# The causal mask in a two-layer attention kernel: a matmul into the scores, or a combined add and reduction on VectorE

## The chip, the cores and the metric

One core of a Trainium2 chip runs the whole program in one launch. The metric is device time in microseconds (us), as a median over runs. TensorE (PE) multiplies into PSUM, VectorE (DVE) and ScalarE (ACT) read and write PSUM and SBUF, GpSimd (POOL) works in SBUF, and SyncE (SP) issues DMAs. Each engine takes its own instructions strictly in the order in which they are written; engines wait for each other by semaphores.

## What is computed

The input is x of 32 rows x 256 positions x 128 features, fp32. The first layer is causal attention with 16 heads of 64 and a rotation of q and k; the second is a small attention over the 32 rows and a mixture of 8 experts. The change lies in the first:

```
proj = x @ W_in.T + b_in                      # x is layer-normed
q, k, v = ...;  q = _rope(q, sin, cos);  k = _rope(k, sin, cos)
att = jnp.einsum('bhqd,bhkd->bhqk', q, k) * scale
mask = jnp.tril(jnp.ones((t, t), dtype=bool))
att = jnp.where(mask[None, None], att, -inf)
att = jax.nn.softmax(att, axis=-1)
y = jnp.einsum('bhqk,bhkd->bhqd', att, v)     # then @ W_out.T + b_out, layer norm, residual
```

## The kernel before

The first layer (`attention_part`) takes most of 1,150 us of the span, the second (`second_part`, about 735 us) is the same in both kernels.

The first layer goes row by row (32 rows), and in each row head pair by head pair: 8 pairs, so 8 steps (0 to 7) a row. It is a pipeline written out by hand: in step u of row b each engine works on other pairs, and the queues hold this order:

- **TensorE**, in `step` (line 606): `mask_scores` for pair u+1 (line 565: identity times mask, two bf16 matmuls of 256 columns, one per head, which seed the PSUM scores with 0 or -1e30), `weigh_values` for pair u-2 (602), `score` for pair u+1 (578, adds q times k on top of the seed), `turn_probs` for pair u-1 (589, six transposes), a side job, and `project_qk` for the next row (534). Side jobs (SIDE_JOB, line 195) are v0, v1, out0, out1, v2, v3, xT and none in steps 0 to 7.
- **VectorE** (line 486): `turn` (437, rotation products out of `qk_p`, two instructions), in steps 3 and 4 `add_bias` (459), in step 7 `low_half_x` (425), `invert_sums` (454), `maxima` for pair u+1 (446), and then in step 2 `normalise`, in step 4 `normalise_end` and `finish`, in step 6 `finish_end` (475, 481).
- **ScalarE** (line 360): `copy_heads` for pair u-2 (346), in four steps `copy_values` (333), `copy_turned` for pair u-1 (340), `exponentials` for pair u+1 (354, four instructions, each with a read of its sum), and at the end of step 3 and 5 a logarithm and an exponential of two numbers for a layer norm (`root`), in step 6 a copy of x (379).
- **GpSimd**: `add_turned` (286) and `weigh` (293, 296: divide by the sums).

Two buffers tie the steps together. `qk_p` is single: `project_qk` waits for the `turn` before it. `turned_p` is single too, and the heads' output lies in it: `turn_probs` waits until ScalarE has copied the heads of the pair before (`heads_done`), and that copy stands in ScalarE's queue behind the exponentials of the step before. `scores` is double. A pair has two blocks of queries: the later 128 queries against all 256 keys, then the first 128 against 128 keys, so a `scores` bank holds 256 and then 128 columns, one bank per head:

```
BLOCKS = ((0, 0, COLS), (1, COLS, 128))
KEYS = COLS + 128
```

Only columns 128 to 384 of a bank hold key blocks that the mask touches.

Of the kernel before, what the change touches and what calls it, by code (L numbers as in the profile page):

```python
# [92 lines left out]
def attention_part(nc, x, w_qkv, w_out, bias_qk, bias_v, bias_out, turns, identity, masks, x1, second):  # L93
# [4 lines left out]
    with ctx:  # L98
# [19 lines left out]
        ident_h = sb("ident_h", [128, 128], BF16)  # L118
        mask_f = sb("mask_f", [128, 2 * 128])
        mask_sb = sb("mask_sb", [128, 2 * 128], BF16)  # L120
        ones_row = sb("ones_row", [1, 128])
        eps_col = sb("eps_col", [128, 1])
        spacer = sb("spacer", [128, 1])

# [185 lines left out]
        def _(act):  # L310
            for dst, src in ((ident[:, :], identity), (bqk_sb[:, :], bias_qk), (mask_f[:, :], masks), (bv_sb[:, :], bias_v),
                             (bout_sb[:, :], bias_out), (wout_sb[:, :, :], w_out), (turn_sb[:, :, :, :], turns)):
                act.dma_start(dst, src).then_inc(const_loaded, 16)
# [34 lines left out]
            def exponentials(row, u):  # L348

                act.wait_ge(max_done, row.count(PAIRS, u + 1))  # L350
                wait(act, probsT_ready, row.count(PAIRS, u - 3))
                for t, at, keys in BLOCKS:
                    for h in range(2):
                        last = act.activation(probs[u % 4][:, h, at:at + keys], scores[u % 2][:, h, at:at + keys], ACT.Exp,  # L354
                                              bias=neg_max[u % 4][:, t, h:h + 1], accum_out=sums[u % 4][:, t, h:h + 1])
                last.then_inc(exp_done, 1)
# [33 lines left out]
        def _(dve):  # L390
            dve.wait_ge(const_loaded, 16 * 7)
            dve.memset(ones_row[:, :], 1.0)
            dve.memset(eps_col[:, :], EPS)
            dve.tensor_copy(ident_h[:, :], ident[:, :])
            dve.tensor_copy(mask_sb[:, :], mask_f[:, :]).then_inc(const_made, 1)
# [45 lines left out]
            def maxima(row, u):  # L441

                dve.wait_ge(scores_ready, row.count(PAIRS, u + 1))
                wait(dve, exp_done, row.count(PAIRS, u - 3))
                for t, at, keys in BLOCKS:
                    last = dve.tensor_reduce(neg_max[u % 4][:, t, :], scores[u % 2][:, :, at:at + keys], AXIS_X, ALU.max,  # L446
                                             negate=True)
                last.then_inc(max_done, 1)
# [64 lines left out]
        def _(pe):  # L513
# [47 lines left out]
            def mask_scores(row, u):  # L561

                wait(pe, exp_done, row.count(PAIRS, u - 1))
                for h in range(2):
                    pe.matmul(scores[u % 2][:, h, 128:KEYS], ident_h[:, :], mask_sb[:, :], start=True, stop=False,
                              skip_group_check=True)

            def score(row, u):

                wait(pe, max_done, row.count(PAIRS, u - 1))  # L570
                if u % 2 == 0:
                    pe.wait_ge(rotated, row.count(8, u + 2))
                q, k = qk[row.parity][:, Q_SIDE, u, :], qk[row.parity][:, K_SIDE, u, :]
                for t, at, keys in BLOCKS:
                    first = COLS - 128 if t == 0 else 0
                    for h in range(2):
                        of = slice(64 * h, 64 * h + 64)
                        last = pe.matmul(scores[u % 2][:, h, at:at + keys], q[of, first:first + 128], k[of, 0:keys],  # L578
                                         start=False, stop=True, skip_group_check=True)
                last.then_inc(scores_ready, 1)  # L580
# [25 lines left out]
            def step(b):  # L606
                nxt = b + 1
                for u in range(PAIRS):
                    ahead, n = unit(b, u, 1)
                    if ahead.exists():  # L610
                        mask_scores(ahead, n)
# [611 lines left out]
def host_layouts(inputs):  # L1223
# [12 lines left out]
    def one_if(test):  # L1236
# [23 lines left out]
        "masks": np.concatenate([hidden] * 2, axis=1),  # L1260
# [15 lines left out]
```

## Time and profile before

| | |
|---|---|
| Time, median of 3 runs | 1887.74 us (1887.0 to 1888.32) |
| The profiled execution, its own time | 1887.07 us |
| Its span in the trace | 1885.0 us |
| PE busy | 1755.2 us (93%) |
| DVE busy | 1358.8 us (72%) |
| ACT busy | 1152.9 us (61%) |
| POOL busy | 940.9 us (50%) |
| Mean granted TensorE clock | 0.978 of full speed |

The span is the time between the first and the last instruction that the trace holds; 2.07 us lie around it. Busy shares are averages over both layers. A group's busy time merges overlapping instructions; its mean is of single ones, from start to the end of its writes, so two that follow closely overlap by a little under 0.1 us, and the distance from start to start is what an instruction costs its queue.

### The profile page before, as it was taken

Reading aid. Unit: us, or ns where it says so; the run is one execution under the profiler, and the core shown is the slowest. Engines: PE = TensorE matmul, PEld = TensorE weight load, DVE = VectorE, ACT = ScalarE, POOL = GpSimd, SP = SyncE. Lnnn points to the kernel's source line nnn. Section 1 sums busy time; section 2 is a strip of 40 time slices with the busy share of each in tenths; the row PEclk is TensorE's granted clock in tenths of the full one; section 3 lists DMA queues with packets and bytes.
Section 4 is the critical chain, followed back from the end, with each engine's and each line's share of the span. In section 5 each row is a group of like instructions: output and inputs, shape, how many; then the busy total and the mean of one; then the engine's idle time right before and its main releaser. Section 6 shows DMA issues by size and latency. Waiting matters only on the chain. (4 is left out here: it accounts for less than half of the span.)

```text
span 1885.0 us, 50888 instructions
## 1 busy us (share of the span) xinstructions
PE 1755.2 (93%) x17106; PEld 1463.3 (78%) x17106; DVE 1358.8 (72%) x3502; ACT 1152.9 (61%) x3345; POOL 940.9 (50%) x1255
## 2 busy tenths in 40 slices
PE   4999999999999999999999994599999999999997
PEld 3777877877777778778777773488887888888886
DVE  4667677676776676766767753678888888888885
ACT  2777777677677777776776762355554545545552
POOL 1756666666666666666666662134333333433322
PEclk8999999999999999999999996799999999999998
DMA  4323223223222232232232220000000100000000
GB/s 163 76 69 77 74 70 78 67 70 80 65 72 75 69 78 70 70 78 68 69 80 65 73 59 24 19 2 19 18 19 19 35 18 19 18 19 18 18 15 22
DMA packets 104380, 99.78 MB, mean 53 GB/s; under 512 B 20673, under 2 KB 70722, under 8 KB 103874
## 3 DMA queue, kind: packets, MB, share of 16 engines
q1 hardware_dynamic: 103392, 96.79, 20.0%
q8 instruction: 90, 1.47, 0.3%
q10 hardware_dynamic: 866, 1.26, 0.2%
q14 instruction: 32, 0.26, 0.1%
HBM read 22.47 MB, written 8.39 MB: 16 GB/s over the span
## 5 line engine op out<-in xcount | busy, mean ns | idle before, releaser
L437 DVE SCALAR_TENSOR_TENSOR turned_ab<-qk_p,bqk_sb,turn_sb 128x512 f32<-128x512 f32 x512 | 360.4, 745 | 261.5 <-PE qk_p L534 261.1
L286 POOL TENSOR_TENSOR qk<-turned_ab,swapped_b 128x512 f32<-128x512 f32 x256 | 326.2, 1274 | 412.3 <-DMA swapped_b<-turned_ab 350.0
L354 ACT ACTIVATE probs<-scores,neg_max 128x256 f32<-128x256 f32 (+1 forms) x1024 | 414.9, 424 | 5.8 <-DVE neg_max L446 5.7
L340 ACT ACTIVATE probs_T<-turned_p 128x768 f32<-128x768 f32 x256 | 207.9, 812 | 243.7 <-PE turned_p L589 243.7
L446 DVE TENSOR_REDUCE neg_max<-scores 128x2 f32<-128x512 f32 (+1 forms) x512 | 260.5, 550 | 53.2 <-PE scores L578 51.3
L1131 PEld LDWEIGHTS down<-w_sb,mid 128*128 128x128 f32 x2048 | 248.1, 192 | 10.3
L895 ACT ACTIVATE mid<-up 128x512 f32<-128x512 f32 x256 | 149.3, 606 | 168.7 <-PE up L1122 163.6
L1131 PE MATMUL down<-w_sb,mid 128*128 128x128 f32 x2048 | 250.1, 276 | 0.0
L589 PE MATMUL turned_p<-ident,probs 128*128 128x128 f32 x1536 | 222.0, 281 | 26.4 <-ACT heads_T L346 21.2
L534 PE MATMUL qk_p<-x_hl,w_hl 128*128 128x256 f32 x1536 | 234.8, 288 | 6.0 <-DVE turned_ab L437 6.0
L296 POOL TENSOR_SCALAR probs<-probs,inv 128x256 f32<-128x256 f32 x512 | 239.0, 479 | 0.0
L578 PE MATMUL scores<-qk 64*128 64x256 f32 (+1 forms) x2048 | 236.5, 349 | 0.0
L602 PE MATMUL turned_p<-probs_T,v_sb 128*64 128x256 f32 (+1 forms) x2048 | 224.3, 340 | 5.4 <-ACT probs_T L340 5.4
L534 PEld LDWEIGHTS qk_p<-x_hl,w_hl 128*128 128x128 f32 x1536 | 208.5, 190 | 20.1 <-DVE turned_ab L437 8.8
L578 PEld LDWEIGHTS scores<-qk 64*128 64x128 f32 x2048 | 175.9, 186 | 55.7 <-issue 44.0
L354 ACT ACTIVATION_READ_ACCUMULATOR probs<-scores,neg_max 128x1 f32 x1024 | 217.6, 212 | 0.0
L589 PEld LDWEIGHTS turned_p<-ident,probs 128*128 128x128 f32 x1536 | 163.9, 141 | 61.7 <-issue 36.5
L977 DVE SCALAR_TENSOR_TENSOR acc<-down,gates,acc 128x128 f32<-128x128 f32 x512 | 143.0, 342 | 84.5 <-PE down L1131 82.0
L602 PEld LDWEIGHTS turned_p<-probs_T,v_sb 128*64 128x64 f32 x2048 | 124.7, 136 | 99.1 <-issue 39.6
L293 POOL TENSOR_TENSOR probs<-probs,inv 128x256 f32<-128x256 f32 x256 | 157.0, 613 | 25.4 <-DVE inv L454 24.1
L844 POOL TENSOR_TENSOR root<-mv,eps_ct 128x4 f32<-128x4 f32 x48 | 20.4, 425 | 241.1 <-DVE mv L959 241.1
L346 ACT ACTIVATE heads_T<-turned_p 128x256 f32<-128x256 f32 x256 | 99.3, 388 | 63.1 <-PE turned_p L602 59.4
(118 smaller groups left out, 2753.2 us busy)
## 6 DMA issues: line engine op xcount, KB each, us to landing
swapped_b<-turned_ab SPq DMA_DIRECT2D x1024, 64.0 KB, 2.0
x_in<-in_x SPq DMA_DIRECT2D x32, 128.0 KB, 2.2
x_res<-in_x SPq DMA_DIRECT2D x32, 128.0 KB, 2.3
x<-x_new SPq DMA_DIRECT2D x32, 128.0 KB, 1.9
xb<-x SPq DMA_DIRECT2D x16, 256.0 KB, 3.6
xr<-x SPq DMA_DIRECT2D x16, 256.0 KB, 3.1
out<-fin SPq DMA_DIRECT2D x64, 64.0 KB, 1.8
w_sb<-in_w SPq DMA_DIRECT2D x2, 1024.0 KB, 8.1
```

The costliest lines, as they stand in the source:

```text
L286: pool.tensor_tensor(qk[row.parity][:, side, 2 * j:2 * j + 2, :], turned_ab[n % 4][:, 0, :, :], swapped_b[n % 4][:, :, :], ALU.add).then_i ...
L293: pool.tensor_tensor(p[:, :, COLS:KEYS], p[:, :, COLS:KEYS], i[:, 1, :].unsqueeze(2).to_broadcast([128, 2, 128]), ALU.mult)
L296: last = pool.tensor_scalar(p[:, h, 0:COLS], p[:, h, 0:COLS], i[:, 0, h:h + 1], 1.0, ALU.mult, ALU.mult)
L340: act.activation(probs_T[u % 2][:, :], turned_p[:, 0:2 * KEYS], ACT.Copy).then_inc(probsT_copied, 1)
L354: last = act.activation(probs[u % 4][:, h, at:at + keys], scores[u % 2][:, h, at:at + keys], ACT.Exp, bias=neg_max[u % 4][:, t, h:h + 1], ...
L437: last = dve.scalar_tensor_tensor(out=turned_ab[n % 4][:, :, c, :], in0=part, scalar=bqk_sb[:, col:col + 1], in1=turn_sb[:, side, :, :], o ...
L446: last = dve.tensor_reduce(neg_max[u % 4][:, t, :], scores[u % 2][:, :, at:at + keys], AXIS_X, ALU.max, negate=True)
L534: last = pe.matmul(qk_p[:, c * COLS:(c + 1) * COLS], w_hl[:, of_w, at:at + 128], x_hl[row.parity][:, of_x, :], start=c == 0 and i == 0, st ...
L578: last = pe.matmul(scores[u % 2][:, h, at:at + keys], q[of, first:first + 128], k[of, 0:keys], start=False, stop=True, skip_group_check=True)
L589: last = pe.transpose(turned_p[:, h * KEYS + to:h * KEYS + to + 128], probs[u % 4][:, h, of:of + 128], ident[:, :])
L602: last = pe.matmul(heads_p[64 * h:64 * h + 64, first:COLS], v[:, t, f:f + HEAD_DIM], p[:, at:at + COLS - first], start=t == 0, stop=t == 1)
L1131: last = pe.matmul(down[e % 2][:, t * D:(t + 1) * D], mid[e % 2][:, half, 128 * t:128 * t + 128], w2_sb[:, e, half, :], start=half == 0, s ...
```

## The change

Three things go together. `mask_scores` is gone, and `score` writes its products with `start=True` in place of adding to the seed; it waits for the exponentials that last read that buffer. In `maxima`, two reductions (each over both heads) are replaced by four combined instructions, one per head and block: each reads scores and a fp32 mask in SBUF, writes -(score + mask) back over the scores in PSUM, and takes the smallest of them along the row, which is the negated maximum. The exponentials read the scores with `scale=-1.0`. In the hardware loop over rows a one-column memset stands before them.

```diff
-                wait(dve, exp_done, row.count(PAIRS, u - 3))
+                wait_apart(dve, exp_done, row.count(PAIRS, u - 3), spacer_max[:, u % 4:u % 4 + 1])
                 for t, at, keys in BLOCKS:
-                    last = dve.tensor_reduce(neg_max[u % 4][:, t, :], scores[u % 2][:, :, at:at + keys], AXIS_X, ALU.max,
-                                             negate=True)
+                    for h in range(2):
+                        s = scores[u % 2][:, h, at:at + keys]
+                        last = dve.tensor_tensor_reduce(s, s, mask_sb[:, COLS - keys:COLS], -1.0, 3.0e38, ALU.add, ALU.min,
+                                                        neg_max[u % 4][:, t, h:h + 1])
...
-                        last = act.activation(probs[u % 4][:, h, at:at + keys], scores[u % 2][:, h, at:at + keys], ACT.Exp,
+                        last = act.activation(probs[u % 4][:, h, at:at + keys], scores[u % 2][:, h, at:at + keys], ACT.Exp, scale=-1.0,
...
-            def mask_scores(row, u):
+            def score(row, u):
 
                 wait(pe, exp_done, row.count(PAIRS, u - 1))
-                for h in range(2):
-                    pe.matmul(scores[u % 2][:, h, 128:KEYS], ident_h[:, :], mask_sb[:, :], start=True, stop=False,
-                              skip_group_check=True)
-
-            def score(row, u):
-
-                wait(pe, max_done, row.count(PAIRS, u - 1))
...
-                                         start=False, stop=True, skip_group_check=True)
+                                         start=True, stop=True)
...
-                    if ahead.exists():
-                        mask_scores(ahead, n)
...
-        "masks": np.concatenate([hidden] * 2, axis=1),
+        "masks": np.concatenate([0 * hidden, hidden], axis=1),
```

TensorE's queue where step 7 of a row ends and step 0 of the next begins, before (`turned_p` in the 64-wide rows is the heads' part of that tile):

```order
L534 MATMUL qk_p<-x_hl1,w_hl 128x256 x5
L565 MATMUL scores1<-mask_sb,ident_h 128x256 [waits exp_done]
L565 MATMUL scores1<-mask_sb,ident_h 128x256
L602 MATMUL turned_p<-probs_T0,v_sb0 64x256 [waits probsT_copied]
L602 MATMUL turned_p<-probs_T0,v_sb0 64x256
L602 MATMUL turned_p<-probs_T0,v_sb0 64x128 x2
L578 MATMUL scores1<-qk1 128x256 [waits max_done]
```

The same place now (the loop's branch stands between the two steps here):

```order
L534 MATMUL qk_p<-x_hl0,w_hl 128x256 x5
L226 REGISTER_ALU
L226 COMPARE_AND_BRANCH
L595 MATMUL turned_p<-probs_T0,v_sb1 64x256 [waits probsT_copied]
L595 MATMUL turned_p<-probs_T0,v_sb1 64x256
L595 MATMUL turned_p<-probs_T0,v_sb1 64x128 x2
L571 MATMUL scores1<-qk0 128x256 [waits exp_done]
```

The two mask matmuls are gone, the heads' matmuls follow the projection, and the wait for the exponentials stands in front of the scores.

VectorE's queue where step 4 ends and step 5 begins, before:

```order
L90 MEMSET spacer 128x1 [waits out_step]
L469 BN_AGGR mv_out<-stat_out 128x2 x2
L431 REGISTER_ALU
L83 REGISTER_ALU [waits qk_ready]
L437 SCALAR_TENSOR_TENSOR turned_ab0<-qk_p,bqk_sb,turn_sb 128x2x256 [waits rotated,swapped0]
L437 SCALAR_TENSOR_TENSOR turned_ab0<-qk_p,bqk_sb,turn_sb 128x2x256
L454 RECIPROCAL inv1<-sums1 128x4 [waits weighed,exp_done]
L446 TENSOR_REDUCE neg_max2<-scores0 128x2 [waits exp_done,scores_ready]
L446 TENSOR_REDUCE neg_max2<-scores0 128x2
```

And now (ISA is the combined instruction; the second ISA row of each two hands out its extreme):

```order
L435 SCALAR_TENSOR_TENSOR turned_ab0<-qk_p,bqk_sb,turn_sb 128x2x256
L454 RECIPROCAL inv1<-sums1 128x4 [waits weighed,exp_done]
L90 MEMSET spacer_max 128x1 [waits exp_done,scores_ready]
L446 ISA scores0,neg_max2<-scores0,mask_sb 128x256
L446 ISA neg_max2 128x1
L446 ISA scores0,neg_max2<-scores0,mask_sb 128x256
L446 ISA neg_max2 128x1
L446 ISA scores0,neg_max2<-scores0,mask_sb 128x128
L446 ISA neg_max2 128x1
L446 ISA scores0,neg_max2<-scores0,mask_sb 128x128
L446 ISA neg_max2 128x1
```

Nine instructions stand between the reciprocal and the signal to ScalarE, where two stood. The order of everything else is as it was.

## Rows read from the trace of the kernel before

**Rows 1.** Windows view: PE, PEld, DVE, ACT, POOL busy us, PE clock, DMA share, GB/s.

```profile
200.00:400.00 200.00, 196.54 (x1654) 157.71 (x1654) 142.26 (x337) 145.69 (x519) 127.78 (x185) 1.00 0.29 73
```

**Rows 2.** Timeline of PE, steps 1 and 2 (start us, length us, count; idle before).

```profile
703.94 0.39 PE L565 MATMUL scores<-mask_sb,ident_h 128*128 128x256 bf16 x2
704.26 0.87 PE L602 MATMUL turned_p<-probs_T,v_sb 128*64 128x256 f32 x8
705.06 0.92 PE L578 MATMUL scores<-qk 64*128 64x256 f32 x8
705.92 0.87 PE L589 MATMUL turned_p<-ident,probs 128*128 128x128 f32 x6
708.04 0.39 PE L565 MATMUL scores<-mask_sb,ident_h 128*128 128x256 bf16 x2
...
713.23 0.39 PE L565 MATMUL scores<-mask_sb,ident_h 128*128 128x256 bf16 x2
```

**Rows 3.** Timeline of PE: the transposes of steps 5, 6, 7 and 0.

```profile
724.50 0.87 PE L589 MATMUL turned_p<-ident,probs 128*128 128x128 f32 x6
...
728.66 0.85 PE L589 MATMUL turned_p<-ident,probs 128*128 128x128 f32 x6
...
732.66 0.85 PE L589 MATMUL turned_p<-ident,probs 128*128 128x128 f32 x6 [0.33 <-ACT heads_T L346]
...
736.38 0.85 PE L589 MATMUL turned_p<-ident,probs 128*128 128x128 f32 x6 [0.25 <-ACT heads_T L346]
```

**Rows 4.** Timeline of ACT: the first row's start, then step 7.

```profile
44.97 0.47 ACT L354 ACTIVATE probs<-scores,neg_max 128x256 f32<-128x256 f32 x1 [4.59 <-DVE neg_max L446]
...
734.25 0.47 ACT L354 ACTIVATE probs<-scores,neg_max 128x256 f32<-128x256 f32 x1
734.60 0.20 ACT L354 ACTIVATION_READ_ACCUMULATOR probs<-scores,neg_max 128x1 f32 x1
734.69 0.47 ACT L354 ACTIVATE probs<-scores,neg_max 128x256 f32<-128x256 f32 x1
...
735.83 0.40 ACT L346 ACTIVATE heads_T<-turned_p 128x256 f32<-128x256 f32 x1
```

**Rows 5.** Timeline of DVE: the first row's start, step 1, steps 4 to 0.

```profile
43.92 1.01 DVE L446 TENSOR_REDUCE neg_max<-scores 128x2 f32<-128x512 f32 x2
...
704.29 1.41 DVE L437 SCALAR_TENSOR_TENSOR turned_ab<-qk_p,bqk_sb,turn_sb 128x512 f32<-128x512 f32 x2 [1.63 <-PE qk_p L534]
...
706.03 1.02 DVE L446 TENSOR_REDUCE neg_max<-scores 128x2 f32<-128x512 f32 x2 [0.25 <-PE scores L578]
...
721.45 0.78 DVE L419 TENSOR_SCALAR x_norm<-x_in,mv_in,rstd_in 128x128 f32<-128x128 f32 x2
...
722.92 1.41 DVE L437 SCALAR_TENSOR_TENSOR turned_ab<-qk_p,bqk_sb,turn_sb 128x512 f32<-128x512 f32 x2
...
729.65 1.13 DVE L475 TENSOR_SCALAR att<-att,mv_out,rstd_out 128x128 f32<-128x128 f32 x2
...
731.35 1.40 DVE L437 SCALAR_TENSOR_TENSOR turned_ab<-qk_p,bqk_sb,turn_sb 128x512 f32<-128x512 f32 x2
732.67 0.41 DVE L425 TENSOR_TENSOR x_hl<-side_p,x_hl 128x256 fp32r<-128x256 f32 x1
733.00 0.16 DVE L454 RECIPROCAL inv<-sums 128x4 f32<-128x4 f32 x1
...
736.08 0.18 DVE L454 RECIPROCAL inv<-sums 128x4 f32<-128x4 f32 x1 [0.26 <-ACT probs L354]
```

**Rows 6.** Groups by shape (count | busy us, mean ns): PE of 400 to 1000, DVE whole.

```profile
L565 PE MATMUL scores<-mask_sb,ident_h 128*128 128x256 bf16 x278 | 54.6, 278 | 0.0
...
L459 DVE TENSOR_TENSOR att<-side_p,ball_sb 128x128 f32<-128x128 f32 x64 | 18.0, 281 | 18.8 <-PE side_p L544 18.8
L425 DVE TENSOR_TENSOR x_hl<-side_p,x_hl 128x256 fp32r<-128x256 f32 x32 | 13.1, 409 | 1.6 <-ACT x_hl L379 1.6
L90 DVE MEMSET spacer<- 128x1 f32 x52 | 3.1, 59 | 0.0
```

More of the change, by code:

```diff
@@ L117, in attention_part @@
         ident = sb("ident", [128, 128])
-        ident_h = sb("ident_h", [128, 128], BF16)
-        mask_f = sb("mask_f", [128, 2 * 128])
-        mask_sb = sb("mask_sb", [128, 2 * 128], BF16)
+        mask_sb = sb("mask_sb", [128, COLS])
         ones_row = sb("ones_row", [1, 128])
@@ L123, in attention_part @@
         spacer = sb("spacer", [128, 1])
+        spacer_max = sb("spacer_max", [128, 4])
         x_in = [sb(f"x_in{i}", [128, TILES, D]) for i in range(2)]
@@ L310, in _ @@
         def _(act):
-            for dst, src in ((ident[:, :], identity), (bqk_sb[:, :], bias_qk), (mask_f[:, :], masks), (bv_sb[:, :], bias_v),
+            for dst, src in ((ident[:, :], identity), (bqk_sb[:, :], bias_qk), (mask_sb[:, :], masks), (bv_sb[:, :], bias_v),
                              (bout_sb[:, :], bias_out), (wout_sb[:, :, :], w_out), (turn_sb[:, :, :, :], turns)):
@@ L392, in _ @@
             dve.memset(ones_row[:, :], 1.0)
-            dve.memset(eps_col[:, :], EPS)
-            dve.tensor_copy(ident_h[:, :], ident[:, :])
-            dve.tensor_copy(mask_sb[:, :], mask_f[:, :]).then_inc(const_made, 1)
+            dve.memset(eps_col[:, :], EPS).then_inc(const_made, 1)
             dve.wait_ge(bv_product, 1)
```

## The prediction

> **What bounds the kernel now.** I read the windows first, to see which stretch the change touches. In the first layer TensorE is busy 196.5 of 200 us at a granted clock of 1.00, which is its 2.4 GHz level, VectorE 142.3 and ScalarE 145.7 [rows 1]. The second layer stays as it is. So TensorE is nearly full, and VectorE has 58 us of 200 to give. But that is a mean over eight unlike steps, and the order is fixed by hand, so I went on to the timelines and followed one row of x, step by step, by the start of the transposes, which I call P0 to P7.
>
> Step 1 is a plain one [rows 2]: mask at 703.94, heads 0.32 later, scores 0.80 after that, transposes 0.86 after those, the next mask at 708.04. It lasts 4.10 us with no wait: TensorE bounds it. Steps 2 and 3, with the output projection, last 5.19 each (708.04 to 713.23) and are bound by TensorE too. The later ones are not: P5 to P6 is 4.16, P6 to P7 4.00, P7 to P0 3.72, and the last two end in a wait for ScalarE's copy of the heads, 0.33 and 0.25 us [rows 3]. This is a loop through ScalarE: transposes, copy, four exponentials, heads, next transposes. From the first exponential at 734.25 to the heads' copy at 735.83 are 1.58, and the transposes start 0.55 after that, at 736.38: 2.13 from the first exponential to the next transposes [rows 3, 4]. The first exponential in turn starts 1.59 after its transposes (732.66 to 734.25). That makes 3.72, a floor under every step; the layer norm's two small activations at the end of step 5 and the copy of x at the end of step 6 stand in the same loop, and 4.16 and 4.00 less 3.72 give them 0.44 and 0.28. Taking steps 0 and 4, with the same kind of side job, as step 1, a row is 4.10 + 4.10 + 5.19 + 5.19 + 4.10 + 4.16 + 4.00 + 3.72 = 34.56 us, and 32 rows about 1,106.
>
> The maxima have hardly any slack in this: in step 1 they run from 706.03 to 707.05 [rows 5], and the first exponential may start, by its copy, at 705.92 + 1.59 = 707.51. From the end of maxima to exponentials that wait for them are 0.04 (44.93 to 44.97) [rows 4, 5]. Whatever the combined instructions add beyond 0.42 us arrives at the exponentials, and from there at the next transposes.
>
> **What goes from TensorE.** The two mask matmuls take 0.32 us of the queue in each step. Their own streaming is 2 x 0.11 (0.39 long together, less a mean of 0.278 for one, is the distance from start to start [rows 2, 6]); the other 0.10 is a gap before the heads' matmuls, which are 64 wide. Scores and transposes also follow a change of shape with such a gap, so I expect it to stay: 0.22 goes, bounds 0.22 to 0.32. It counts only where TensorE bounds the step, steps 0 to 4 at most: P0 to P1 3.88, P1 to P2 3.88, P2 to P3 and P3 to P4 4.97, P4 to P5 3.88. If VectorE cost nothing, a row would be 21.58 + 4.16 + 4.00 + 3.72 = 33.46, which is 1.1 less, or 35 us in all; with 0.32 it would be 33.0 and 50 us. That is the whole prize. Removed setup (two small casts) lies in a wait for loads and is worth nothing; the exponentials' scale is a constant and I cost it at nothing.
>
> **What comes onto VectorE.** No row shows the combined instruction, nor a write of VectorE into PSUM, nor its read-out. Nearest rows: a two-input add from PSUM and SBUF takes 281 ns for 128 columns and 409 for 256 [rows 6], and start to start it is 0.08 less, 0.33 for 256 (732.67 to 733.00) [rows 5], so 0.20 for 128. The three-operand instruction takes 0.66 for 512 columns start to start (1.41 less its mean of 0.745), which is 0.40 for 256 and 0.27 for 128; it carries a per-partition scalar and the new one only constants, so I take 0.34 and 0.21. The read-out: the memset of one column, which like it has no input, is 0.06 [rows 6], and the reciprocal of four is 0.17 long [rows 5]; on ScalarE the same read-out costs 0.09 start to start though it is 0.20 long (734.60 to 734.69) [rows 4]. I take 0.09, bounds 0.06 and 0.17. With the spacer memset of 0.06, which stands behind the wait for the scores, and 0.08 because the last one's end counts:
>
> D = 0.06 + 2 x 0.34 + 2 x 0.21 + 4 x 0.09 + 0.08 = 1.60 us, bounds 1.36 (0.06 + 0.66 + 0.40 + 0.24) and 2.16 (0.06 + 0.80 + 0.54 + 0.68 + 0.08), where 1.02 stood [rows 5].
>
> The estimate lies nearest the two-input add, whose form it shares. The Trainium skill speaks against the whole trade: "VectorE: DVE Perf Modes", Rules for kernel authors, says that chained VectorE instructions do not overlap and that one should have few of them; here two become eight with a memset. Its cost table there (The TRN2 errata: 120 cycles plus one per column for a PSUM source at 0.96 GHz) agrees in size with the rows of 281 and 409 ns, and if nothing overlapped, an estimate from that page would be D = 1.80 and, by the working below, some 1,920 us.
>
> **The walk through a row.** Let W be the start of the heads' matmuls. The scores are readable 1.77 later (0.80, then 705.06 to 706.03), the transposes start 1.66 later. `turn` starts about 0.10 after W and takes 1.32 (731.35 to 732.67), the reciprocal 0.18, a bias 0.20. The exponentials start 0.04 after the maxima or 1.59 after P, whichever is later, and the next transposes come no sooner than 2.13 after that.
> - Steps 0 to 3: by VectorE P to P is 1.77 + D + 0.04 + 2.13 - 1.66 = 3.88, the same as TensorE's: no loss. 3.88 + 3.88 + 4.97 + 4.97.
> - Step 4: the bias makes the maxima start 0.04 late, 3.92.
> - Step 5: behind the maxima of step 4 stand 1.47 us of layer norm work (721.45 to 722.92) [rows 5]. VectorE is free at W4 + 1.81 + 1.60 - 0.08 + 1.47 = 4.80, but the projection is there at W4 + 3.98. Before, this was 0.2 late and harmless. Now `turn` is 0.82 late, the maxima end 4.03 after W5 and P6 comes at 4.07 + 0.44 + 2.13 = 6.64 where P5 was at 1.70: 4.94, against 4.16.
> - Step 6: the late transposes give VectorE its time back, and ScalarE's 4.00 stays.
> - Step 7: 1.70 us of the other layer norm (729.65 to 731.35) stand in front. The reciprocal of step 6 waits for exponentials (X at 4.07 after W5, done 1.83 later as from 734.25 to 736.08), maxima of step 6 end 3.70 after W6, VectorE is free at 5.32; `turn` 1.32, the low half of x 0.33, reciprocal 0.18, D: maxima of step 7 end 8.75 after W6, P0 comes at 10.92, P7 was at 6.72: 4.20, against 3.72.
>
> The sum is 3.88 + 3.88 + 4.97 + 4.97 + 3.92 + 4.94 + 4.00 + 4.20 = 34.76, 0.20 more than 34.56, or +6.4 us over 32 rows: 1.1 us per row go from TensorE, and 1.3 come back where VectorE's extra 0.58 us meet the layer norms. Against the profiled execution that is 1887.07 + 6.4 = 1893.5, and the median lies 0.7 above that execution: **1894 us**.
>
> The walk repeated at D = 1.45 gives 34.14 and at 1.65 34.97, so 4.2 us per row of x for each 1 us of D, which stands in the distances of steps 1, 4, 5 (twice, as step 4's delays it) and 7: 0.1 us of D is 13 us of time. No change is at D = 1.55. At D = 1.36 the row is 33.75 and the time 1,862 (with the full 0.32 from TensorE 0.1 less in each of four steps, 1,849); at 2.16 it is 37.1, 1,969.
>
> GpSimd's weighing follows the reciprocal and is needed a step later, with about 1 us left even when `turn` is 0.8 late. I see no new bound there, nor in the clock, since TensorE's gaps stay shorter than 0.5 us in the plain steps.
>
> **Rivals.**
> - *The read-out is cheap and the maxima fit* (D under 1.5): for it, ScalarE's 0.09 and the memset's 0.06; against it, that a reduction's end has to be waited for. D of 1.40 gives 0.15 x 4.2 = 0.63 less than a row before, so 1,888 - 20 = 1,868. It ends on the other side and decides at 1.55. Chance 0.33.
> - *Nothing overlaps and VectorE becomes the bound* (D of 1.8 to 2.2): every plain step goes to 4.1 to 4.4 us, and 1.95 gives 1,888 + 0.4 x 4.2 x 32 = 1,941. For it, the length of 0.17 of the smallest computing instruction. Chance 0.19.
> - *The write gets in the way of the read*: scores are read from and written to the same bank. If each column took two turns, D would grow by 0.27 for each 256 columns and 0.13 for 128, by 0.8 to 2.4, and the time would be 1,894 + 108 = 2,002. "PSUM — Partial Sum Buffer", PSUM bank collisions raise a hardware error, in the Trainium skill says each bank is a RAM of its own that engines may not share in a cycle; whether one engine's read and write may is what this rival turns on. No row shows either. Chance 0.06.
> - *TensorE's prize comes whole*, since VectorE's work lies in its 58 idle us of 200: 1,838. Against it stand the steps 4 to 7, where it is not idle. It is the far end of the first rival, 0.03 of its chance.
>
> **How the numbers follow.** The forecast case (D 1.5 to 1.8) has 0.42. The range 1,852 to 1,968 reaches the bounds of D and leaves out the last two rivals and a little more. A measurement of this kernel can tell 0.2%, 3.8 us, from no change; that is 0.03 us of D to either side of 1.55. Faster by more: all of the first rival and 0.02 of the forecast case, 0.35. Within: 0.09. Slower: 0.56. The two signs hold almost equal parts, so the forecast case's own range matters: 1,881 to 1,920.
>
> **What would show it.** In the profile after, the combined instruction for 256 columns should be about 0.41 to 0.47 us long, the four and their read-outs 1.5 to 1.8 from first start to last end. TensorE's heads should follow the projection with a gap of 0.1. P5 to P6 should have grown to about 4.9 and P7 to P0 to 4.2, with waits of the transposes for ScalarE's heads, and of ScalarE's exponentials for VectorE where there were none; P2 to P3 should be 4.97. I am wrong if the plain steps carry a wait, if the steps behind the layer norms have not grown, or if the 128-column instruction costs far from 0.2 start to start.

## The result, and the profile after

The changed kernel takes 1868.59 us, median of 4 runs (1865.45 to 1872.28), against 1887.37 us, median of 4 runs of the kernel before on the same chip (1884.1 to 1888.32). The ratio is 0.9907, interval 0.989 to 0.9925: **faster by 0.9%, 18.8 us**. The forecast was 1894 us and slower. The time lies inside the range; the direction is wrong, and the case that came is the first rival's (D of 1.40 there, 1.37 measured). That its 1,868 us were met as well is luck, as the third point of the account below shows.

| | before | after |
|---|---|---|
| Profiled execution, own time | 1887.07 | 1872.28 |
| Its span | 1885.0 | 1870.4 |
| PE busy | 1755.2 (93%) | 1705.6 (91%) |
| DVE busy | 1358.8 (72%) | 1436.6 (77%) |
| ACT busy | 1152.9 (61%) | 1152.1 (62%) |
| Granted TensorE clock | 0.978 | 0.978 |

The windows view of after, the stretch and the columns of [rows 1]: TensorE gave up 8.8 of 196.5 us, VectorE took on 15.4.

```profile
200.00:400.00 200.00, 187.73 (x1571) 153.81 (x1571) 157.65 (x667) 147.18 (x522) 129.90 (x188) 1.00 0.30 74
```

**The new instructions.** The groups by shape of DVE from 400 to 1000 us of after (count | busy us, mean ns of one | idle before). CUSTOM_DVE_ANT_0 is the combined instruction and DVE_READ_ACCUMULATOR2_ANT its read-out.

```profile
L446 DVE CUSTOM_DVE_ANT_0 scores<-scores,mask_sb 128x256 f32<-128x256 f32 x282 | 114.2, 446 | 5.7 <-issue 4.8
L446 DVE CUSTOM_DVE_ANT_0 scores<-scores,mask_sb 128x128 f32<-128x128 f32 x282 | 81.8, 331 | 0.0
L446 DVE DVE_READ_ACCUMULATOR2_ANT neg_max<- 128x1 f32 x564 | 79.5, 141 | 0.0
```

The timeline of DVE in step 1 of after, the place of 706.03 in [rows 5]:

```profile
700.44 1.41 DVE L435 SCALAR_TENSOR_TENSOR turned_ab<-qk_p,bqk_sb,turn_sb 128x512 f32<-128x512 f32 x2 [0.84 <-PE qk_p L534]
701.77 0.17 DVE L454 RECIPROCAL inv<-sums 128x4 f32<-128x4 f32 x1
702.11 0.43 DVE L446 CUSTOM_DVE_ANT_0 scores<-scores,mask_sb 128x256 f32<-128x256 f32 x1 [0.18 <-issue]
702.14 0.06 DVE L90 MEMSET spacer_max<- 128x1 f32 x1
702.46 0.14 DVE L446 DVE_READ_ACCUMULATOR2_ANT neg_max<- 128x1 f32 x1
702.46 0.47 DVE L446 CUSTOM_DVE_ANT_0 scores<-scores,mask_sb 128x256 f32<-128x256 f32 x1
702.84 0.14 DVE L446 DVE_READ_ACCUMULATOR2_ANT neg_max<- 128x1 f32 x1
702.84 0.33 DVE L446 CUSTOM_DVE_ANT_0 scores<-scores,mask_sb 128x128 f32<-128x128 f32 x1
703.09 0.14 DVE L446 DVE_READ_ACCUMULATOR2_ANT neg_max<- 128x1 f32 x1
703.09 0.33 DVE L446 CUSTOM_DVE_ANT_0 scores<-scores,mask_sb 128x128 f32<-128x128 f32 x1
703.34 0.14 DVE L446 DVE_READ_ACCUMULATOR2_ANT neg_max<- 128x1 f32 x1
```

Each read-out starts in the same hundredth of a microsecond as the next combined instruction (702.46, 702.84, 703.09). It is 0.14 long and costs the queue nothing; only the last one's end counts. The memset starts 0.03 after the first combined instruction and pushes the rest back by 0.02 (from the first combined instruction to the second it is 0.35 here, and 0.33 in run 11, which has no memset there). So D = 703.48 - 702.11 = **1.37**, made of 0.35 + 0.38 + 0.25 + 0.25 + 0.14. From 128 to 256 columns the mean grows by 446 - 331 = 115 ns, 0.9 ns a column: reading and writing the same bank does not take two turns.

**A row without a disturbance.** The timeline of PE of after, the transposes from step 7 on, the counterpart of [rows 3]:

```profile
690.41 0.85 PE L582 MATMUL turned_p<-ident,probs 128*128 128x128 f32 x6 [0.53 <-ACT heads_T L346]
...
694.27 0.84 PE L582 MATMUL turned_p<-ident,probs 128*128 128x128 f32 x6 [0.39 <-ACT heads_T L346]
...
698.12 0.87 PE L582 MATMUL turned_p<-ident,probs 128*128 128x128 f32 x6
...
701.99 0.87 PE L582 MATMUL turned_p<-ident,probs 128*128 128x128 f32 x6
...
706.94 0.87 PE L582 MATMUL turned_p<-ident,probs 128*128 128x128 f32 x6
...
711.90 0.87 PE L582 MATMUL turned_p<-ident,probs 128*128 128x128 f32 x6
...
715.78 0.87 PE L582 MATMUL turned_p<-ident,probs 128*128 128x128 f32 x6
...
720.04 0.85 PE L582 MATMUL turned_p<-ident,probs 128*128 128x128 f32 x6 [0.33 <-ACT heads_T L346]
...
724.04 0.84 PE L582 MATMUL turned_p<-ident,probs 128*128 128x128 f32 x6 [0.52 <-ACT heads_T L346]
```

| Distance | before | forecast | after |
|---|---|---|---|
| P7 to P0 | 3.72 | 4.20 | 3.86 |
| P0 to P1 | 4.07 | 3.88 | 3.85 |
| P1 to P2 | 4.10 | 3.88 | 3.87 |
| P2 to P3 | 5.19 | 4.97 | 4.95 |
| P3 to P4 | 5.19 | 4.97 | 4.96 |
| P4 to P5 | 4.10 | 3.92 | 3.88 |
| P5 to P6 | 4.17 | 4.94 | 4.26 |
| P6 to P7 | 3.99 | 4.00 | 4.00 |
| Row | 34.53 | 34.76 | 33.63 |

The plain steps shrank as forecast, and the two steps behind the layer norms (P5 to P6, P7 to P0) grew, but by 0.09 and 0.14 in place of 0.77 and 0.48.

**Every second row is long.** If all 32 rows were like this one, the gain would be 32 x 0.90 = 29 us. It is 19. The very next row has its steps at 3.90, 4.89, 3.84, 4.96, 4.95, 3.87, 4.31 and 4.00: 34.72, with the excess in one step; the long rows are 34.5 to 34.8. The timeline of DVE of after shows what happens between steps 7 and 0:

```profile
725.64 0.13 DVE L446 DVE_READ_ACCUMULATOR2_ANT neg_max<- 128x1 f32 x1
727.87 1.41 DVE L435 SCALAR_TENSOR_TENSOR turned_ab<-qk_p,bqk_sb,turn_sb 128x512 f32<-128x512 f32 x2 [2.10 <-issue]
729.20 0.17 DVE L454 RECIPROCAL inv<-sums 128x4 f32<-128x4 f32 x1
729.29 0.43 DVE L446 CUSTOM_DVE_ANT_0 scores<-scores,mask_sb 128x256 f32<-128x256 f32 x1
```

And the timeline of ACT of after, just behind it:

```profile
728.90 0.81 ACT L340 ACTIVATE probs_T<-turned_p 128x768 f32<-128x768 f32 x1 [1.10 <-PE turned_p L582]
730.69 0.47 ACT L354 ACTIVATE probs<-scores,neg_max 128x256 f32<-128x256 f32 x1 [0.97 <-DVE neg_max L446]
```

VectorE's `turn` starts 2.10 us late and nothing in the trace releases it ("issue"). The maxima are late, the exponentials wait 0.97 for them, and the next transposes (732.83) wait for the heads. This is where the hardware loop, which has two rows of x in its body, branches back. The waits view of DVE of after (us in total, times, longest) has it 12 times; the profile before has no such line.

```profile
DVE turned_ab L435 <- issue: 22.4, 12, 2.2
```

The queue that loads instructions, on the page of before (packets, MB, share):

```profile
q14 instruction: 32, 0.26, 0.1%
```

The same queue on the page of after:

```profile
q14 instruction: 95, 0.78, 0.1%
```

The 63 further transfers are about 5 for each of the 13 turns of the loop (it takes 26 of the 32 rows, two a turn), 8 KB each. So two questions went to the chip: is D and the walk what decides the undisturbed rows, and what brings the late turn.

### The profile page after: what moved, and what is told of

It reads as the page before. It is cut to its first block and busy times, and to the rows that moved or that the text cites. A ratio compares the mean times of both kernels' runs of the same rounds, so it can differ in the third digit from the quotient of the medians.

```text
span 1870.4 us, 51593 instructions
## 1 busy us (share of the span) xinstructions
PE 1705.6 (91%) x16594; PEld 1437.6 (77%) x16594; DVE 1436.6 (77%) x5244; ACT 1152.1 (62%) x3345; POOL 946.7 (51%) x1255
## 5 line engine op out<-in xcount | busy, mean ns | idle before, releaser
L446 DVE CUSTOM_DVE_ANT_0 scores<-scores,mask_sb 128x256 f32<-128x256 f32 (+1 forms) x1024 | 334.6, 389 | 12.6 <-issue 6.8
L296 POOL TENSOR_SCALAR probs<-probs,inv 128x256 f32<-128x256 f32 x512 | 245.2, 493 | 0.0
L534 PE MATMUL qk_p<-x_hl,w_hl 128*128 128x256 f32 x1536 | 238.6, 291 | 5.1 <-DVE turned_ab L435 5.1
L446 DVE DVE_READ_ACCUMULATOR2_ANT neg_max<- 128x1 f32 x1024 | 144.5, 141 | 0.0
```

Of the source, the lines that this page charges most:

```text
L296: last = pool.tensor_scalar(p[:, h, 0:COLS], p[:, h, 0:COLS], i[:, 0, h:h + 1], 1.0, ALU.mult, ALU.mult)
L446: last = dve.tensor_tensor_reduce(s, s, mask_sb[:, COLS - keys:COLS], -1.0, 3.0e38, ALU.add, ALU.min, neg_max[u % 4][:, t, h:h + 1])
L534: last = pe.matmul(qk_p[:, c * COLS:(c + 1) * COLS], w_hl[:, of_w, at:at + 128], x_hl[row.parity][:, of_x, :], start=c == 0 and i == 0, st ...
```

## The experiments

The expectations were written run by run and name earlier runs by their labels: e1 and e2 are runs 1 and 2 below, e3 is run 3, e7 run 4, e4 run 5, e5 run 6, e6 run 7, e8 run 8, e9 run 9, e11 run 10, e10 run 11 and e12 run 12. Times are medians, and ratios are to the kernel before on the same chip, with 95% intervals. Row lengths are from the timeline of PE, transposes to transposes.

**1. TensorE's half alone.** The maxima are the two reductions of before; the mask is left out.

```diff
-                    for h in range(2):
-                        s = scores[u % 2][:, h, at:at + keys]
-                        last = dve.tensor_tensor_reduce(s, s, mask_sb[:, COLS - keys:COLS], -1.0, 3.0e38, ALU.add, ALU.min,
-                                                        neg_max[u % 4][:, t, h:h + 1])
+                    last = dve.tensor_reduce(neg_max[u % 4][:, t, :], scores[u % 2][:, :, at:at + keys], AXIS_X, ALU.max,
+                                             negate=True)
```

> TensorE's half of the change alone: the kernel before without its mask matmuls, scores written with start=True; VectorE keeps its two reductions. The mask is left out of the computation altogether, so attention is not causal here. Theory (TensorE bounds steps 0 to 4 only, ScalarE's loop the rest): rows of x of 3.87 + 3.87 + 4.95 + 4.95 + 3.87 + 4.17 + 4.00 + 3.73 = 33.41 us against 34.53 before, so 36 us less, about 1,851. Rival (TensorE is the bound everywhere, and 0.32 us go in each of 256 steps): 82 us less, 1,805.

Measured: 1847.67 us (1845.85 to 1854.44), ratio 0.9801 (0.9776 to 0.9827). Rows are 33.36, but for three early ones (33.42 to 33.79, up to 278 us): the plain steps 3.84 to 3.87 and 4.95, P5 to P6 4.16 and P7 to P0 3.72, as before. Three of its transposes, of steps 6, 7 and 0, in the timeline of PE:

```profile
707.29 0.85 PE L582 MATMUL turned_p<-ident,probs 128*128 128x128 f32 x6 [0.23 <-ACT heads_T L346]
...
711.28 0.85 PE L582 MATMUL turned_p<-ident,probs 128*128 128x128 f32 x6 [0.52 <-ACT heads_T L346]
...
715.00 0.85 PE L582 MATMUL turned_p<-ident,probs 128*128 128x128 f32 x6 [0.25 <-ACT heads_T L346]
```

TensorE's prize is some 39 us against the kernel before on its chip, 0.23 in each of five steps and nothing in three. Of it the change keeps 19.

**2. VectorE's half alone.** The mask matmuls stay on TensorE, and VectorE does the combined instructions too.

```diff
+            def mask_scores(row, u):
...
+                for h in range(2):
+                    pe.matmul(scores[u % 2][:, h, 128:KEYS], ident_h[:, :], mask_h[:, :], start=True, stop=False,
+                              skip_group_check=True)
...
-                                         start=True, stop=True)
+                                         start=False, stop=True, skip_group_check=True)
```

> VectorE's half alone: the mask matmuls stay and the combined instructions are added (the mask is then added twice, which changes nothing in the result). Theory (D of 1.37 us is short enough for the plain steps, VectorE is late only behind the layer norms in steps 4 and 6, and its longer loop body costs about 1 us each time the hardware loop goes round): rows of 34.8 us, 8 us more, and up to 13 for the loop, so 1,896 to 1,908. Rival (the combined instructions cost nothing, since VectorE has 58 idle us of 200): 1,887. Rival (every step is delayed by the extra 0.35 us): 90 us more.

Measured: 1899.04 us (1896.38 to 1909.59), ratio 1.0078 (1.0052 to 1.0104). Rows are 34.99 and 35.14 to 35.22; the plain steps are as before (4.07 to 4.10, 5.19), P5 to P6 too (4.17), and P7 to P0 is about 4.17 where it was 3.72. The instruction queue moves 95 transfers here too, and `turn` starts late 12 times, 18.8 us in all. VectorE's part by itself costs 12 us, though TensorE does not get shorter: it meets the loop through ScalarE behind the second layer norm, in P7 to P0, and the late turns come on top.

**3. A longer D.** The spacer memset, which stands in front of the combined instructions, gets 240 columns.

```diff
-        spacer_max = sb("spacer_max", [128, 4])
+        spacer_max = sb("spacer_max", [128, 240])
...
-                wait_apart(dve, exp_done, row.count(PAIRS, u - 3), spacer_max[:, u % 4:u % 4 + 1])
+                wait_apart(dve, exp_done, row.count(PAIRS, u - 3), spacer_max[:, :])
```

> The kernel after, with the one-column memset ahead of the combined instructions made 240 columns long, inside the hardware loop (26 of 32 rows): D goes from 1.37 to about 1.61, the value of the forecast, and nothing else changes. Theory (the walk through a row is right and only D was mis-sized): 4.2 us per row for 1 us of D, 0.24 x 4.2 x 26 = 26 us more than the kernel after, about 1,895. Rival (the walk overstates how a late VectorE delays the row): less than 8 us more, under 1,877.

Measured: 1879.32 us (1877.62 to 1880.91), ratio 0.9963 (0.9948 to 0.9978). The memset is only 0.26 long and costs 0.17 start to start, so D grew to 1.51 and not as meant. The timeline of DVE:

```profile
706.46 0.26 DVE L90 MEMSET spacer_max<- 128x240 f32 x1 [0.25 <-PE scores L571]
706.63 0.41 DVE L446 CUSTOM_DVE_ANT_0 scores<-scores,mask_sb 128x256 f32<-128x256 f32 x1
...
707.83 0.14 DVE L446 DVE_READ_ACCUMULATOR2_ANT neg_max<- 128x1 f32 x1
```

Undisturbed rows are 33.95: P5 to P6 is 4.57, the rest within 0.03 of the changed kernel. Only one step answers yet, with 2.3 us a row for each us of D.

**4. The same with 340 columns**, for a D of 1.6, where the forecast stood.

> The kernel after with a memset of 340 columns ahead of the combined instructions. With 240 columns D had grown from 1.37 only to 1.51, as the memset costs 0.175 us from start to start. Now D should be 1.61, the value forecast. Theory A (the walk as forecast: 4.2 us per row for 1 us of D from 1.5 on): undisturbed rows of 34.4 us, 15 us more than with 240 columns, about 1,894. Theory B (the slope stays at the 2.2 that 1.37 to 1.51 showed, since only P5 to P6 grows): rows of 34.17, 6 us more, 1,885.

Measured: 1887.18 us (1882.89 to 1890.76), ratio 1.0 (0.9984 to 1.0017). The memset takes 0.26 start to start, and D is 704.86 - 703.26 = 1.60 by the timeline of DVE:

```profile
703.26 0.34 DVE L90 MEMSET spacer_max<- 128x340 f32 x1
703.52 0.41 DVE L446 CUSTOM_DVE_ANT_0 scores<-scores,mask_sb 128x256 f32<-128x256 f32 x1
...
704.72 0.14 DVE L446 DVE_READ_ACCUMULATOR2_ANT neg_max<- 128x1 f32 x1
```

Undisturbed rows are 34.33: P1 to P2 and P4 to P5 went to 4.00, P5 to P6 to 4.68 and P7 to P0 to 3.94. From 1.51 to 1.60 a row grows by 0.38, about 4 us for each us of D, which is near the walk's 4.2. **At the D that the forecast took, the change gains nothing.** But the late turns are in this time too: without them it would be some 10 us less (an estimate from runs 6, 9 and 10 below), as an undisturbed row of 34.33 is still 0.20 under the 34.53 of before, 6 us over 32 rows.

**5. A shorter loop body.** If the late turn comes from loading instructions, fewer of them should end it. The spacer memset goes, and so do those waits that are implied by another one: scores of a pair are there only after the swap, the weighing and the exponentials that the dropped waits name, since TensorE's own queue or its inputs wait for them. VectorE waits for the scores before the reciprocal.

```diff
-                wait(dve, swapped[n % 4], row.count(2 * 64, 64 * (n // 4)))
...
-                dve.wait_ge(scores_ready, row.count(PAIRS, u + 1))
-                wait_apart(dve, exp_done, row.count(PAIRS, u - 3), spacer_max[:, u % 4:u % 4 + 1])
...
-                wait(dve, weighed, row.count(PAIRS, u - 3))
+                ready(row, u)
```

> The kernel after with VectorE's loop body cut from 277 to 253 instructions: the 16 memsets go, as the wait for the scores now stands in front of the reciprocal, and so do three waits that others imply (for the exponentials in the maxima, for the swapped halves in the rotation, for the weighed pairs in the reciprocal). The work is the same. Theory (the late first rotation after each turn of the loop, an idle time of 2.1 us without a releaser, comes from loading the instructions of a body that has grown too long): all rows take 33.6 us where every second takes 34.6 now, 13 us less, about 1,856, and no instruction transfers inside the loop. Rival (the branch itself or something else is slow, whatever the length): the long rows stay, 1,866 to 1,870.

Measured: 1864.99 us (1857.96 to 1869.7), ratio 0.9871 (0.9841 to 0.99). In the loop, rows are 33.71 to 33.80 from 247 us on, no late turn is left, and the queue moves 35 transfers. One step pays: with the wait ahead of the reciprocal the maxima of step 4 start 0.1 later, and P5 to P6 is 4.37. That is some 4 of the 9 us by which the time missed the expected 1,856; the rest was not followed.

**6. The same, with the wait behind the reciprocal in step 4** (and the memset there).

```diff
+                if u == 5:
+                    wait_apart(dve, scores_ready, row.count(PAIRS, u + 1), spacer_max[:, 0:1])
...
-                if nrow.exists():
+                if nrow.exists() and u != 4:
```

> The run with the short loop body again, without its side effect: there the wait for the scores in front of the reciprocal made step 4's maxima 0.1 us late and P5 to P6 4.38 instead of 4.27. Here step 4 keeps its wait and memset between the reciprocal and the combined instructions; 255 instructions in VectorE's loop body. Theory (loading of instructions made every second row long): every row 33.6 us, 16 us less than a loop half of whose rows take 34.6, so about 1,855. Rival (the profiled time, not the rows, is what counts, and something after the first layer takes it back): 1,862 to 1,867 as for the first short body.

Measured: **1856.43 us** (1854.31 to 1859.71), ratio 0.9839 (0.9817 to 0.9862), the fastest version that computes the whole result. In the loop, rows are 33.56 to 33.62 from 247 us on. Steps 6 to 1 in the timeline of PE, where the changed kernel had its long step between the last two:

```profile
746.71 0.84 PE L588 MATMUL turned_p<-ident,probs 128*128 128x128 f32 x6 [0.28 <-ACT heads_T L346]
...
750.70 0.85 PE L588 MATMUL turned_p<-ident,probs 128*128 128x128 f32 x6 [0.52 <-ACT heads_T L346]
...
754.56 0.84 PE L588 MATMUL turned_p<-ident,probs 128*128 128x128 f32 x6 [0.38 <-ACT heads_T L346]
...
758.41 0.87 PE L588 MATMUL turned_p<-ident,probs 128*128 128x128 f32 x6
```

So the changed kernel has lost 12 us of the 31 that it could have had. About 2 of them are the memsets and waits (undisturbed rows of 33.63 there, 33.57 here), the other 10 are the late turns.

**7. The layer norm's end one step later**, to take it out of the way of step 5, on top of version 6.

```diff
-                    if u == 4 and new.exists():
+                    if u == 5 and new.exists():
                         normalise_end(new)
```

> The same, and the input's layer norm scaling (two instructions, about 0.7 us) moved from behind step 4's maxima to behind step 5's, so that less work stands before step 5's rotation. Theory (P5 to P6 is long because VectorE comes late out of step 4): P5 to P6 falls from 4.27 to the floor of 4.16 and nothing else grows: 0.1 us per row, 3.5 us less than the short body. Rival (the work is only pushed to step 6, whose late rotation makes P6 to P7 or P7 to P0 longer): no change or a little more.

Measured: 1860.89 us (1853.21 to 1861.36), ratio 0.9842 (0.9815 to 0.9869). Rows are 33.58 to 33.66 but for one of 34.00: P5 to P6 keeps its 4.22, and P7 to P0 is 3.87 to 3.96. Nothing gained. The theory that this norm alone makes P5 to P6 longer than 4.16 fell.

**8. The kernel before, with a longer loop.** By the text of the programs the change adds 7 VectorE instructions to each of the 16 steps in the loop's body, 112. Here 112 memsets of one column are added to the kernel before, where VectorE idles.

```diff
+                    if u < 4 and not b.static:
+                        for i in range(14):
+                            dve.memset(pad[:, 16 * u + i:16 * u + i + 1], 0.0)
```

> The kernel before with 14 one-column memsets behind the maxima in each of steps 0 to 3, inside the hardware loop, where VectorE idles 1.2 us and more: its loop body has 277 instructions as in the kernel after, 165 before. Theory (a body of that length is loaded again in each turn of the loop): about 63 more instruction transfers than before, and an idle time of VectorE without a releaser of 1 to 2 us in each of the 13 turns; the time grows by 0 to 8 us, as the reductions leave some slack. Rival (the combined instructions themselves bring the transfers): no transfers in the loop, no idle time, 1,887.

Measured: 1897.03 us (1891.82 to 1903.29), ratio 1.0053 (1.0035 to 1.007). The first layer is undisturbed (34.53 in all rows of the loop from 287 us on, 16 transfers from 60 to 1100 us where before has 14 and the changed kernel 80). What became longer is the second layer, whose code is untouched: from its first cast (1167.43) to the span's end 734 us where before has 720, with 33 instruction transfers in place of 13. So the same number of added instructions does not by itself bring the late turn. Why the second layer became longer stays open: runs 9 and 10 below have 33 transfers there too, and by the same measure their second layers take 724 and 722 us.

**9 and 10. The short loop, padded.** The version of run 6 with memsets put back behind the maxima of steps 0 to 3: 22 for a turn of the loop, then 38.

```diff
+                    if u < 4 and not b.static:
+                        for i in range((3, 3, 3, 2)[u]):
+                            dve.memset(pad[:, 16 * u + i:16 * u + i + 1], 0.0)
```

The second has (5, 5, 5, 4).

> The shortened loop of e5_short_loop_2 (255 VectorE instructions for two rows of x) with 22 memsets of one column each put back, eleven a row (3, 3, 3 and 2) behind the maxima of steps 0 to 3, where VectorE idles for more than a microsecond: the loop body has 277 VectorE instructions again, as in the changed kernel, while every wait stays as in the fast version. Theory L (the late turn of every second row comes from the length of a loop body that holds combined instructions, since they are what is fetched anew at the back edge): every second row is about 1 us longer again (34.5 beside 33.6), VectorE shows a turn that starts late with no releaser once in two rows, the instruction queue moves near 95 transfers, and the time is 1856 + 13 = 1869 us. Theory W (it came from the waits for scores and exponentials that the short version dropped): all rows stay near 33.6, the instruction queue near 35 transfers, 1857 us.

Measured: 1859.76 us (1855.12 to 1863.13), ratio 0.9864 (0.9842 to 0.9886), all rows of the loop from 243 us on 33.57. The memsets cost nothing where they stand. Theory L, which saw the late turn come back with 22 memsets, missed: the waits that the short version dropped are instructions too, and the next expectation counts them.

> As e9_short_loop_padded, which stayed clean, but with 38 memsets for two rows of x in place of 22 (5, 5, 5 and 4 a row). The trace of the changed kernel holds 51593 instructions and that of e9 51299, 294 fewer or about 18 a turn of the loop, because the waits that the short version dropped are instructions too; with 16 more memsets a turn the loop here is within about 3 instructions of the changed kernel's. Theory L (length of the loop body, with an edge between e9 and the changed kernel): every second row is 34.5 again, the instruction queue near 95 transfers, 1869 us. Theory W (the waits themselves, or where they stand): all rows 33.6, the queue below 60 transfers, 1860 us.

Measured: 1871.35 us (1870.49 to 1872.51), ratio 0.9909 (0.9889 to 0.9929). Every second row is 34.6 to 34.8, the others 33.56. The waits view of DVE of this second kernel shows the late turn:

```profile
DVE turned_ab L435 <- issue: 26.7, 12, 2.3
```

Its timeline of DVE shows one of them:

```profile
386.10 0.13 DVE L446 DVE_READ_ACCUMULATOR2_ANT neg_max<- 128x1 f32 x1
388.42 1.41 DVE L435 SCALAR_TENSOR_TENSOR turned_ab<-qk_p,bqk_sb,turn_sb 128x512 f32<-128x512 f32 x2 [2.19 <-issue]
```

The DMA view from 60 to 600 us has for the queue that loads instructions, in the first kernel:

```profile
q14 instruction: 15, 0.12, 0.1%
```

And in the second:

```profile
q14 instruction: 44, 0.36, 0.2%
```

These two kernels differ in 16 one-column memsets a turn, in a place where VectorE idles, and in nothing else: the length of the loop's code brings the late turn. It costs 12 us between the two medians, and 9 when each is taken against the kernel before on its own chip (1887.16 and 1889.33). No wait and no combined instruction differs.

**11. Between the two.** The changed kernel without the spacer and the wait that it belongs to, and with the wait for the scores ahead of the reciprocal in all steps.

> The changed kernel with the spacer memset and its waits taken away and the wait for the scores put before the reciprocal in all steps: 261 VectorE instructions in the loop body, between 255 (no late turn) and 277 (one in two rows). Theory L with an edge between 261 and 277: rows all near 33.8 as in e4_short_loop, 1862 us. If the edge lies between 255 and 261, every second row is near 34.8 and the time about 1876 us.

Measured: 1862.16 us (1859.42 to 1866.74), ratio 0.9866 (0.9849 to 0.9883). Rows are 33.81 to 33.88 but for a single one of 34.12; no late turn, 35 transfers.

**12. The kernel before with 160 memsets in the loop** (20 in place of 14 in each of the four steps).

> The kernel before with 20 one-column memsets behind the maxima of each of steps 0 to 3 in the loop, 160 more VectorE instructions for two rows of x than before, where e8_before_long_loop had 112 more and stayed clean in the first layer, and the changed kernel has about 110 more. Theory L: past the edge by far, so VectorE's turn starts late once in two rows and first-layer transfers of the instruction queue go from 19 (before, 60 to 1160 us) to above 60; the late turn falls behind the back edge, where before has 0.33 us of slack, so rows of 34.5 grow to about 35.0 every second time and the time is near 1,905 us. If only combined instructions bring it, rows stay 34.53 in the first layer and the queue near 19 there.

Measured: 1887.1 us (1879.96 to 1892.08), ratio 0.9984 (0.9966 to 1.0002). The late turn is there without any combined instruction, by the waits view of DVE:

```profile
DVE turned_ab L438 <- issue: 18.8, 12, 1.8
```

The page has 94 transfers of the instruction queue, and from 60 to 1160 us there are 80, where before has 17 (the expectation says 19). But rows in the loop are 34.52 from 287 us on, so the half of theory L on the time fell. The timeline of DVE tells why:

```profile
393.39 1.41 DVE L438 SCALAR_TENSOR_TENSOR turned_ab<-qk_p,bqk_sb,turn_sb 128x512 f32<-128x512 f32 x2 [1.58 <-issue]
394.72 0.17 DVE L455 RECIPROCAL inv<-sums 128x4 f32<-128x4 f32 x1
394.80 0.99 DVE L447 TENSOR_REDUCE neg_max<-scores 128x2 f32<-128x512 f32 x2
```

The maxima end at 395.79; the transposes before them started at 394.10, so the exponentials could start at 394.10 + 1.59 = 395.69 at the earliest. The reload is covered but for a tenth, and TensorE's own work bounds that step (P0 to P1 stays at 4.07). The same reload in the changed kernel makes `turn` start at 727.87 with the transposes at 727.94, 0.64 nearer to them than here, and the maxima behind it are 0.4 longer: about 1.1 us of it come through to the row (34.72 against 33.63).

## Why the prediction was wrong

The forecast failed in its direction, on one term of the sum for D, with a second error that worked the same way and one effect that was not foreseen.

1. **The read-out in D was mis-sized: D 1.60 forecast, 1.37 measured.** Four read-outs and the last one's end were put at 4 x 0.09 + 0.08 = 0.44, with bounds of 0.06 and 0.17 for one read-out. Measured are 0 start to start for three of the four, and 0.14 for the last one to its end: 0.30 less. The memset, taken at 0.06, costs 0.02. The combined instructions went the other way: with 0.34 and 0.21 they were put at 1.10, and they take 0.33, 0.38, 0.25 and 0.25, which is 1.21 (their length was right, 0.41 to 0.47 forecast and 0.446 measured). So D lies inside its bounds only by luck, a hundredth above 1.36: the sum of that lower bound had 0.24 for the read-outs and no last end, and combined instructions that were too short. The bound of 0.06 for a read-out was the memset's length of 59 ns [rows 6], not its distance from start to start, and no row showed that distance for an instruction without an input.
2. **The walk overstated what D costs.** At D = 1.60 it gives 34.76 and run 4 has 34.33; at 1.51, 34.38 and 33.95; at 1.37, 33.79 and 33.63. The reciprocal was charged with 0.18 where work follows it directly, and 0.09 is what it costs (729.20 to 729.29, in the timeline above). P5 to P6 has two such places: the forecast's 4.94 less 2 x 0.09, and less 2 x 0.23 for the shorter D, is 4.30 (an estimate by the walk's own terms), and 4.26 was measured. P7 to P0 has two as well. The slope was near from D = 1.51 on, and 2.3 below that, where only P5 to P6 answers; the walk kept 4.2 down to 1.36.
3. **Not foreseen: the reload of instructions at the loop's branch**, some 10 us by run 6 against the changed kernel, 9 to 12 by runs 9 and 10. It brought the result back towards the forecast: version 6 is 38 us below it, the changed kernel 25. It is also why the time fell on the first rival's 1,868, which knew of no late turn; that hit is luck.

Right were: TensorE's part (0.23 a step, the 0.10 gap stays, five steps of eight; run 1 gives 33.36 for 33.46 forecast, and the rival with the whole prize, 1,838, is out); that P5 to P6 and P7 to P0 are the steps that grow, and which wait appears there; and that writing over the scores in their bank is free of a second turn. That the decision was set at a D near 1.55, and run 4 stands at no change with 1.60, is in part luck: the walk charged too much for D, and the late turns, which it did not have, make up for it.

The prediction weighed a rule of the Trainium skill against the change ("VectorE: DVE Perf Modes", Rules for kernel authors): few VectorE instructions, because none overlap. The measurement differs and decides: eight instructions with a memset end after 1.37 us, 0.43 before the estimate of 1.80 by that rule. The rule that bears on them stands on the same page of the Trainium skill, under Two Vector instructions with no wait between them, which says that an instruction is held back until all earlier ones are done only where its operands begin in other quadrants than those before, and that an accumulator read counts as an instruction without inputs. All operands here begin at partition 0, and the trace agrees: the read-outs start together with the next instruction.

On the reload, the runs show first: 16 memsets a turn bring about 5 transfers of 8 KB and 2.2 us of idle VectorE at each branch (runs 9 and 10). "Runtime: NRT & Kernel Launch", Instruction fetch mechanics, in the Trainium skill states that an engine holds two blocks of 256 instructions, filled in sequence, and that a taken branch to a target outside of them stalls for a load. A reading that would fit, argued and not shown: a body that touches two blocks stays, one that touches three is loaded anew each turn, and which it does hangs on its length and on where it starts. Then the same 112 instructions may be harmless in run 8 and not in the changed kernel, whose code ahead of the loop is longer too. No run here moved the start of the loop alone.

## What to carry to other kernels

Cost a short instruction by its distance from start to start in the queue, and bound one whose form no row shows at zero too. Where a prize on the full engine is 1.1 us a row and the price falls on another engine's chain, find the duration at which the two are equal, and measure that one duration before anything else. After adding instructions to a hardware loop, look at the instruction queue's transfers and for idle time "issue" behind the branch: dropping implied waits and spacers from the body was worth 12 us here, nearly two thirds of what the whole change gained. The same late start cost nothing in the kernel before, so look at whether the work behind the branch has slack to cover it.

## What the runs showed of the hardware

- The read-out of a combined VectorE instruction is 0.14 us long and costs nothing start to start, since it starts with the next instruction. ScalarE's read-out costs 0.09 [rows 4].
- A combined add and minimum over PSUM scores with a mask in SBUF, written in place, takes 446 ns for 256 columns and 331 for 128: 0.9 ns a column, where the two-input add of [rows 6] has 1.0 (281 and 409).
- A memset of 240 columns costs 0.17 us start to start and one of 340 columns 0.26, and one of a single column 0.02 where it stands beside a long instruction.
- 16 memsets more in the body of a hardware loop, where VectorE idles, cost 12 us (1859.76 to 1871.35; 9 against the kernel before on each chip), through 12 late starts of 2.2 us on VectorE, about half of which was covered. In the kernel before, late starts of 1.6 us cost nothing (run 12).
